# Attention with turned gate rows, interleaved statistics, and another order of exponentials, weighings and residuals

## The diff under test

Gate and logit rows are transposed in full with the identity, and VectorE then adds the four quads in a reduction; before, a product with a folding matrix did both. The gate bias moves into ScalarE's copy. The head norm works on the unscaled variance (the normalizer's square times 1e-5 in place of 1e-5), which drops a reciprocal and some products. Chains of dependent small operations become generators whose steps stand between larger operations. The orders in the slots change.

```diff
 class Chain:
+    def mark(self, ins):              # count, but don't wait
+        self.n += 1
+        ins.then_inc(self.sem, 1)
+        return self.n
+    def past(self, mark):             # wait for a counted one
+        self.engine.wait_ge(self.sem, self.turn * self.per_turn + mark)
...
 def fold_gates(b):        # turn_logits alike, with logit_rows and TURN + 1
-                    ins = T.matmul(gates_ps[:, t, :], g_rows[:, t * P:(t + 1) * P], fold[:, :], start=True, stop=True)
+                    ins = T.transpose(PS[:, GATE, t * P:(t + 1) * P], g_rows[:, t * P:(t + 1) * P], ident[:, :])
...
 TensorE slot:
                 when(front, turn_front, 3)
+                when(front, turn_front, 4)
                 when(last, turn_back, 0, spread)
-                when(front, turn_front, 4)
                 when(front, turn_front, 5)
...
 ScalarE slot:
-                when(last, copy_back, 0, False)
                 when(front, copy_front, 3)
                 when(front, copy_front, 4)
+                when(last, copy_back, 0, False)
...
                 when(last, copy_back, 2, False)
+                when(back, seed_heads, chain)
                 when(b, exponentials, 1)
-                when(back, seed_heads, chain)
+                when(ahead, seed_front, chain)
                 when(last, copy_back, 3, False)
-                when(ahead, seed_front, chain)
                 when(b, copy_head, 0)
+                when(b, exponentials, 2)
                 when(back, normalise_heads, 0)
                 when(front, copy_gates)
-                when(b, exponentials, 2)
                 when(b, copy_head, 1)
+                when(front, softplus, chain)
                 when(last, copy_router)
-                when(front, softplus, chain)
+                when(b, exponentials, 3)
                 when(back, normalise_heads, 1)
-                when(b, exponentials, 3)
...
 VectorE:
             def row_stats(kind, src, chain):
+                seen = []
                 for t in range(ST):
-                    ins = V.bn_stats(stats[kind][:, t, :], src[:, t, :])
-                chain(ins)
...
+                    seen.append(chain.mark(V.bn_stats(stats[kind][:, t, :], src[:, t, :])))
+                    if t > 0:
+                        chain.past(seen[t - 1])
+                        V.bn_aggr(mean_and_var(kind)[:, t - 1, :], stats[kind][:, t - 1, :])
...
-            def gates_first(b, chain):
+            def gates_first(b, heads_of, chain):
                 dve.wait_ge(gates_turned, at(b, 1, 1))
-                chain(V.tensor_tensor(g_pre[:, :, :], gates_ps, bias, ALU.add))
+                last = chain.mark(V.tensor_reduce(g_pre[:, :, :], quads(GATE, GR), AX.X, ALU.add))
+                when(heads_of, head_stats, 0)
                 f = g_pre[:, :, 0:NH]
+                chain.past(last)
                 V.scalar_tensor_tensor(g_t[:, :, :], f, -1.0, f, ALU.mult, ALU.max).then_inc(abs_made, 1)
...
+            def both_stats(back, ahead, chain):
+                parts = back_parts(back, chain) if there(back) else iter(())
...
+                for t in range(ST):
+                    seen.append(chain.mark(V.bn_stats(stats[0][:, t, :], x_front[:, t, :])))
+                    next(parts, None)
...
 VectorE slot:
                 when(b, weigh, 0)
-                when(back, back_stats, chain)
-                when(ahead, front_stats, chain)
+                both_stats(back, ahead, chain)
...
-                when(back, back_norm, chain)
-                when(b, weigh, 1)
+                front_newton = newton_parts(0, ahead, ST, chain) if there(ahead) else iter(())
+                if there(b):
+                    weigh(b, 1, front_newton)
...
                 when(back, residual, 0, chain)
-                when(front, gates_first, chain)
-                when(b, head_stats, 0)
+                if there(front):
+                    gates_first(front, b, chain)
...
                 when(front, gate_maxima)
+                when(b, weigh, 3)
                 when(back, residual, 1, chain)
-                when(b, weigh, 3)
+                when(last, copy_logits)
                 when(back, second_stats, chain)
-                when(last, copy_logits)
                 when(front, gate_tops)
...
                 when(b, head_stats, 2)
-                when(b, head_stats, 3)
-                when(back, second_norm, chain)
+                back_newton = newton_parts(2, back, ST, chain) if there(back) else iter(())
+                if there(b):
+                    head_stats(b, 3, back_newton)
...
+                when(back, second_norm)
```

More of the change, by code:

```diff
@@ L53 @@
 NORM_EPS = 1e-6
+NORM_MOST = 1e15
 SCORE_SCALE = float(DH) ** -0.5
@@ L82, in __call__ @@
         self.engine.wait_ge(self.sem, self.turn * self.per_turn + self.n)
-    def closed(self):
-        assert self.n == self.per_turn, (self.sem, self.n)
+    def mark(self, ins):
[4 more added lines that the diff above has]
+        self.engine.wait_ge(self.sem, self.turn * self.per_turn + mark)
 def build(nc, x, ctx_in, g_xattn, g_ffn, w_ig, b_ig, w_fg, b_fg, ln_w, w_router, w1, b1, w2, b2, out):
@@ L139, in build @@
         zeros = sb("zeros", [P, D], F32, a_mem)
-        gate_bias = sb("gate_bias", [P, GR], F32, a_mem)
+        bias_col = sb("bias_col", [P, 1], F32, a_mem)
         not_after = sb("not_after", [P, P], F32, a_mem)
         tanh_x = sb("tanh_x", [P, 1], F32, a_mem)
+        eps_col = sb("eps_col", [P, 1], F32, a_mem)
         wrouter = sb("wrouter", [P, KT, QUAD], F32, a_mem)
         wgate = sb("wgate", [P, 2 * KT, QUAD], F32, a_mem)
-        fold = sb("fold", [P, GR], F32, a_mem)
         g_rows = sb("g_rows", [P, S], F32, a_mem)
@@ L315, in build, with quads @@
         head_ps = places[:, :, 0:VW]
-        gates_ps = PS[:, GATE, 0:ST * GR].rearrange("p (t g) -> p t g", t=ST)
+        def quads(bank, n):
+            return PS[:, bank, :].rearrange("p (t q g) -> p t g q", t=ST, q=P // QUAD)[:, :, 0:n, :]
         sums_ps = PS[:, GATE, 32:32 + ST * NH].rearrange("p (t h) -> p t h", t=ST)
         max_ps = PS[:, GATE, 64:64 + ST * NH].rearrange("p (t h) -> p t h", t=ST)
-        logit_ps = PS[:, TURN + 1, 0:ST * E].rearrange("p (t e) -> p t e", t=ST)
         def back_ps(t, spread):
@@ L482, in _ @@
             sp.dma_start(wload[NH:GR, :], w_ig).then_inc(const_in, 16)
-            sp.dma_start(gate_bias[:, 0:NH], b_fg.partition_broadcast(P)).then_inc(const_in, 16)
-            sp.dma_start(gate_bias[:, NH:GR], b_ig.partition_broadcast(P)).then_inc(const_in, 16)
+            sp.dma_start(bias_col[0:NH, :], b_fg.rearrange("(h o) -> h o", o=1)).then_inc(const_in, 16)
+            sp.dma_start(bias_col[NH:GR, :], b_ig.rearrange("(h o) -> h o", o=1)).then_inc(const_in, 16)
             sp.dma_start(rload[:, :], w_router).then_inc(const_in, 16)
@@ L585, in _ @@
                 pool.sem_inc(s, START)
+            G.memset(eps_col[:, :], LN_EPS)
+            G.memset(bias_col[:, :], 0.0)
             G.memset(zeros[:, :], 0.0).then_inc(pool_const, 1)
@@ L828, in turn_logits @@
                 for t in range(ST):
-                    ins = T.matmul(logit_ps[:, t, :], logit_rows[:, t * P:(t + 1) * P], fold[:, :], start=True, stop=True)
+                    ins = T.transpose(PS[:, TURN + 1, t * P:(t + 1) * P], logit_rows[:, t * P:(t + 1) * P], ident[:, :])
                 ins.then_inc(logits_made, 1)
@@ L1037, in seed @@
                 act.wait_ge(var_made[kind], at(b, 1, 1))
-                chain(A.activation(small[kind][:, 3, 0:n], small[kind][:, 2, 0:n], ACT.Ln))
+                if kind == 1:
+                    chain(A.activation(small[kind][:, 3, 0:n], small[kind][:, 2, 0:n], ACT.Ln))
+                else:
+                    chain(A.activation(small[kind][:, 3, 0:n], small[kind][:, 1, 0:n], ACT.Ln, bias=eps_col[:, 0:1]))
                 A.activation(small[kind][:, 3, 0:n], small[kind][:, 3, 0:n], ACT.Exp, scale=-0.5).then_inc(seed_made[kind], 1)
@@ L1085, in copy_gates @@
                 act.wait_ge(gates_made, at(b, 1, 1))
-                A.copy(g_rows[:, :], PS[:, GATE, :]).then_inc(gates_copied, 1)
+                A.activation(g_rows[:, :], PS[:, GATE, :], ACT.Identity, bias=bias_col[:, 0:1]).then_inc(gates_copied, 1)
             def normalise_heads(b, half):
@@ L1095, in normalise_heads @@
                         ins = A.activation(hs[:, t, h, 0:DH], hs[:, t, h, 0:DH], ACT.Identity,
-                                           bias=small[1][:, 8, k:k + 1], scale=small[1][:, 9, k:k + 1])
+                                           bias=small[1][:, 8, k:k + 1], scale=small[1][:, 3, k:k + 1])
                 ins.then_inc(heads_normed, 1)
@@ L1159, in _ @@
             A.preload_act_table_set("natural_log_exp_and_others")
+            act.wait_ge(pool_const, 1)
             seed_front(0, fixed)
@@ L1373, in _, with newton_parts, mean_and_var @@
             link = Chain(dve, v_setup)
-            def newton(kind, b, n, chain):
```

(141 more changed lines are left out.)

## The computation

```python
q = layernorm(x)                          # k = v = ctx
ig, fg = gin @ w_igate.T + b_ig, gin @ w_fgate.T + b_fg
log_D = where(ltr, cumsum(log_sigmoid(fg))[s] - cumsum(...)[t], -inf) + ig[t]
D = exp(log_D - max(log_D))
C = (q @ k.T / sqrt(dh)) * D
hst = (C / (max(|sum(C)|, exp(-max_log_D)) + 1e-6)) @ v
hn = (hst - mean) / sqrt(var + 1e-5) * (1 + ln_weight)     # per head
x = x + tanh(g_xattn) * hn
xf = layernorm(x)                         # then the router and the experts
gates = softmax(xf @ Wg.T); topw, topi = top_k(gates, 2)
x = x + tanh(g_ffn) * sum_k topw * (gelu(xf @ W1[e] + b1) @ W2[e] + b2)
```

## Where the time went without the edit

| | |
|---|---|
| time before, median of 3 | 1878.59 us (1877.45 to 1879.71) |
| profiled execution: time, span | 1881.53 us, 1879.8 us |
| TensorE, VectorE, ScalarE busy over the span | 95%, 69%, 59% |
| 140 to 220 us: TensorE busy in two stretches of 40 | 36.95, 37.97 us |
| 140 to 220 us: VectorE busy | 38.10, 38.10 us |
| 140 to 220 us: ScalarE busy | 30.64, 31.28 us |
| outputs of head 0 start, in steady slots | 112.55, 144.75, 176.96, 209.17, 241.38 us |

### Its profile

How to read it: one execution, slowest core, us unless ns; L and a number is a source line. 1 busy time by engine, 2 the same in 40 slices (tenths; PEclk the granted TensorE clock), 3 DMA queues, 4 the chain that set the end, 5 groups by cost and what they waited for, 6 DMA issues and landing times.

```text
span 1879.8 us, 29647 instructions
## 1 busy us (share of the span) xinstructions
PE 1783.9 (95%) x10940; PEld 1565.6 (83%) x10940; DVE 1303.8 (69%) x2954; ACT 1115.7 (59%) x2046; POOL 670.4 (36%) x493
## 2 busy tenths in 40 slices
PE   4999986689999999999999999999999999999997
PEld 3777765588888888888888889888888888888986
DVE  3799988776667665766586658665866686668652
ACT  3668767655656565655565556556655665565553
POOL 1011010225443544353435343544353335343333
PEclk8999997699999999999999999999999999999999
DMA  6365533526554655565556555655565556555544
GB/s 189 100 198 207 187 128 112 151 41 126 99 117 88 126 100 116 93 121 103 113 97 121 98 118 95 119 99 117 102 113 103 112 104 116 100 111 94 98 75 55
DMA packets 175472, 214.50 MB, mean 114 GB/s; under 512 B 18129, under 2 KB 100177, under 8 KB 174305
## 3 DMA queue, kind: packets, MB, share of 16 engines
q0 software_dynamic: 47872, 90.88, 33.1%
q1 hardware_dynamic: 127456, 121.74, 20.6%
HBM read 123.23 MB, written 89.34 MB: 113 GB/s over the span
## 4 chain that ended last, share of the span: by engine, by line
PE 85%; DVE 8%; ACT 3%; issue 2%; DMA 1%; SPq 1%; POOL 0%; POOLq 0%; DVEq 0%; ACTq 0%
PE PS L977 40%; PE PS L946 35%; PE PS L795 2%; PE PS L924 2%; PE PS L786 2%; DVE stats L1386 1%; PE PS L814 1%; DVE decay L1443 1%; PE PS L734 1%; DVE x_lo L1731 1%; DVE stats L1455 1%; DVE xn L1395 1%; DVE x_back L1498 1%; PE PS L748 1%; DVE heads L1493 1%
## 5 line engine op out<-in xcount | busy, mean ns | idle before, releaser
L655 POOL DMA_INDIRECT out_dram<-y_out,slot_row x288 | 478.0, 1660 | 829.4 <-ACT y_out L1296 723.0
L977 PE MATMUL PS<-w_hi,h_lo 128*128 128x512 f32 x2176 | 766.3, 395 | 6.6 <-DVE h_lo L1738 6.6
L946 PE MATMUL PS<-x_hi,w_hi 128*128 128x270 f32 x1792 | 518.8, 290 | 6.1 <-DVE x_lo L1731 4.2
L946 PE MATMUL PS<-x_lo,w_hi 128*128 128x270 f32 x1792 | 516.6, 288 | 0.0
L946 PE MATMUL PS<-x_hi,w_lo 128*128 128x270 f32 x1792 | 516.0, 288 | 0.0
L977 PEld LDWEIGHTS PS<-w_hi,h_lo 128*128 128x128 f32 x2176 | 409.8, 188 | 82.7 <-DVE h_lo L1738 6.1
L977 PE MATMUL PS<-w_lo,h_lo 128*128 128x512 f32 x1152 | 455.1, 395 | 0.0
L946 PEld LDWEIGHTS PS<-x_hi,w_hi 128*128 128x128 f32 x1792 | 338.3, 189 | 29.1 <-issue 4.6
L946 PEld LDWEIGHTS PS<-x_lo,w_hi 128*128 128x128 f32 x1792 | 339.7, 190 | 20.7
L946 PEld LDWEIGHTS PS<-x_hi,w_lo 128*128 128x128 f32 x1792 | 339.3, 189 | 0.0
L977 PEld LDWEIGHTS PS<-w_lo,h_lo 128*128 128x128 f32 x1152 | 217.0, 188 | 28.1
(11 more groups left out here) (192 smaller groups left out, 2208.5 us busy)
## 6 DMA issues: line engine op xcount, KB each, us to landing
w_raw<-in_L_ffn_W_dram SPq DMA_DIRECT2D x128, 256.0 KB, 3.2
w_raw<-in_L_ffn_W_dram SPq DMA_DIRECT2D x64, 512.0 KB, 4.7
x_front<-in_x_dram SPq DMA_DIRECT2D x8, 1024.0 KB, 7.3
vs<-in_ctx_dram SPq DMA_DIRECT2D x32, 256.0 KB, 5.2
maxima<-maxima_rows SPq DMA_DIRECT2D x8, 1024.0 KB, 4.7
x_back<-in_x_dram SPq DMA_DIRECT2D x8, 1024.0 KB, 9.4
out_dram<-x_back SPq DMA_DIRECT2D x8, 1024.0 KB, 6.9
xn_rows<-xn SPq DMA_DIRECT2D x8, 1024.0 KB, 8.2
```

Of the source, the lines that this page charges most:

```text
L655: G.indirect_dma_start(out=out[:, :], out_offset=bass.IndirectOffsetOnAxis(ap=slot_row[0:n, at_rows:at_rows + 1], axis=0), in_=y_out[lanes ...
L946: ins = T.matmul(product_at(k, i), w[:, slot, a, kt * P:(kt + 1) * P], v[:, side, x, kt, :], start=(kt == 0 and n == 0), stop=(kt == 1 and ...
L977: ins = T.matmul(PS[:, YB + u % 2, :], rows, w[:, pair % 4, j, :], start=(i == 0 and n == 0), stop=(i == 3 and n == len(terms) - 1))
```

## Forecast, written ahead of the run

The prediction took a ring of TensorE and VectorE in attention, 32.21 us a batch, as the bound. It summed +1.3 us for some six slots, +8, less 4 for the last slots and tail, to 1883 us, range 1870 to 1894.

## Measured

The edit hardly moved the run time (+0.42%).

The changed kernel takes 1887.24 us (median of 5 runs, 1886.14 to 1888.28) against 1879.22 us; the ratio is 1.0042 with a 95% interval of 1.003 to 1.0055. It is slower by 8 us. TensorE and VectorE have less to do, ScalarE hardly more, and the time still rises.

A forecast was written before the change was run, and what follows sets the result against it.

The forecast's parts named there:

- the third weighing: Attention slot, VectorE: weighing head 3 before the second residual exposes the wait for its scores; 2.4 to 2.5 us lost a slot.
- the savings: Attention ring: TensorE's closed hole, fewer gate operations and shorter statistics and Newton chains shorten it by 1.8 us in sum.
- the sum: Whole kernel: +1.3 us for each of some six slots, +8, less 4 for last slots and tail; +4 us, 1883.
- The ring: Steady attention slots: TensorE and VectorE pass work to each other, 32.21 us a batch, which sets the slot's length.
- The exponentials of head 1 and the softplus: Attention slot: VectorE waits for both, behind head seeds on ScalarE and head statistics; up to another 1 us a slot.
- the closed hole of TensorE: TensorE, between the first back turn and the fifth front turn: 1.15 us closes since the front copies go first.
- the cheaper gate turns: TensorE, gate columns in the ring: four transposes in place of eight fold products save 0.35 us.
- the shorter chains: VectorE, statistics and Newton steps in the ring: a shorter chain saves 0.3 us.
- The last slots and the tail: Two last attention slots and tail: VectorE works alone, so the saved operations count; 4 us off.
- The expert stage: Behind attention, bound by TensorE: takes over any shift at its start one for one.
- The other side: Attention slots: score wait absorbed, VectorE's saved 2 us show fully over eight slots, 1865; faster by over 0.2% had chance 0.25.

## Looking back

### Why the prediction was right in its direction, and half as large as the loss

The prediction forecast 1883 us and a slower kernel; it took 1887.24. The main cause of the outcome is the new order of three things in a slot (the round of one batch through the attention stage, 32.21 us before): the exponentials of head 2 ahead of the first half of the head norms (1.82 us a slot), and the exponentials and the weighing of head 3 ahead of the second half and its residual (1.65 us a slot). With both put back the slot fell from 34.08 to 30.62 us, and the kernel took 1866.94 us, 0.61% less than the kernel before. The rest of the change, taken together, is a gain of 1.59 us a slot, which the orders turned into a loss of 1.87. Of the whole time the first order put back alone gave 6.4 us and the two of head 3 alone 11.5, by the ratios to the kernel before.

That the direction was right was in part luck. The prediction's net loss came from the place of the third weighing, priced above the savings. With only the exponentials of head 2 put back, the changed kernel took 1880.67 us, a ratio of 1.0008 with an interval of 0.9998 to 1.0017: level with the kernel before. What made it slower than that was an order that the sum didn't price.

- The ring. The prediction said that TensorE and VectorE pass the work round, from the first back turn (the first transposes of the second norm) to the turned gates and from the scan to the second norm, and that a slot is as long as this ring. That was right for the kernel before, and also for the changed kernel with the exponentials of head 2 put back, whose slot of 32.26 us the chain fills with TensorE and VectorE but for one copy of 0.59 us. It said net 0.6 us longer for this ring; that run measured 0.05 longer. The path was not right for the changed kernel as it stands, whose chain stays on ScalarE for some 9 us of a slot (180.08 to 189.21), and with all three put back the chain holds no work of TensorE: another ring, of VectorE and ScalarE, is the longer one there.
- The third weighing. The prediction said 2.4 to 2.5 us a slot, since VectorE would have to wait for scores that the residual had hidden. The wait is there (1.96 us ahead of the weighing, none in the kernel before), and in the ring that the prediction summed up the size is near: with only the exponentials of head 2 put back, the chain shows 2.34 us for it. But putting the weighing and its exponentials back gave only 1.65 us a slot, the weighing alone 0.61, since the ring over ScalarE then set the length. With the weighing alone put back, the residual waited 1.53 us for head norms that stood behind the exponentials of head 3. One delay had covered the other, and the sum, which looked at VectorE's order alone, couldn't see that. In the kernel before, the same two moves cost more than the prediction's sum, 3.10 us a slot (35.31 us); there TensorE also waited 3.12 us for the copy of the logits, and its granted clock fell to 0.50 in each slot.
- The step that failed: ScalarE was left out of the ring. The prediction allowed up to 1 us a slot for ScalarE, for the exponentials of head 1 behind the head seeds (first values for the roots of the head norms) and for the softplus (part of the gates), and never priced the exponentials of head 2 ahead of the head norms, though the diff shows the move. These exponentials end at 185.55 us, their mask at 186.39, and they are first used at 192.84, over 6 us later; the head norms that wait behind them end at 188.63, and VectorE has already waited 1.54 us for those, TensorE 1.29 us for the gate copy behind them. With this one order put back a slot fell by 1.82 us and the kernel took 1880.67 us; in the kernel before, the same move alone costs 0.74 us a slot and 0.23% of the time. The Trainium skill, "PSUM — Partial Sum Buffer", section "Engine vs sequencer instructions", says that the queues of ScalarE, VectorE and GpSimd are strictly first in, first out. The trace agrees: on ScalarE, 1.80 us of work that isn't needed for 6 us stood ahead of work that two engines waited for.
- The exponentials of head 1 and the softplus. Their waits came as forecast, 1.17 and 0.53 us on VectorE. They don't explain the loss against the kernel before: both are still there, at the same length, in the run of 1866.94 us, where a slot is 30.62 us. The chain of that run does pass over the seeds and the exponentials of head 1; whether moving the seeds back would shorten that slot further was not tried, nor were the other moves of the change singly.
- The savings. The prediction put 1.8 us on the ring from the closed hole of TensorE, the cheaper gate turns and the shorter chains; measured as a whole, with the orders back, 1.59 us a slot. Since another ring sets that slot, 1.59 is the least that this ring can have saved. With only the exponentials of head 2 put back, where this ring does set the slot, it saved 2.29 us: 2.34 of the weighing less 0.05. The chains show some 0.9 of it for the hole (1.15 forecast), 0.35 for the gate turns (0.35), 0.46 for statistics and Newton steps up to the second norm (0.3), and 0.50 for the residual, which the prediction left out. No run took these terms apart.
- The last slots and the tail. The prediction took 4 us off for them. The slot before the last batch got 1.5 us longer (39.29 against 37.79), and the way from there to the table that opens the expert stage stayed the same (76.96 against 76.89). TensorE's granted clock from 270 to 295 us, around that last slot, was 0.73 against 0.80 before; its share in the 1.5 us was not separated. The gain came at the start instead, 1.66 us until the third batch's outputs. This missed term alone turns +8 into +4, and with it gone the sum would have come to the measured 8 us for the wrong reasons: a ring that measured level, and waits for ScalarE other than the ones that cost.
- The expert stage. That it would take over a shift at its start one for one held nearly: from its table to the end of the span it took 1523.9 us before and 1522.4 in the changed kernel, and the table came 7.2 us later.
- The other side, that the wait for scores would be absorbed because VectorE comes late to it anyway, did not happen: VectorE stood idle for 1.96 us ahead of the weighing. Its time is also summed wrongly: 2 us in each of eight slots are 16, which gives 1863 us and not 1865.

### What to carry to other kernels

When the order of an engine's program changes, take each moved operation and note when its result is first used and who waits for what now stands behind it; an operation that is done 6 us before its use has no business ahead of one that two engines wait for. Follow the ring over all engines, not only over the two that are busiest: ScalarE was busy for some 30 of 40 us and still set the length of a slot. And when several order moves come in with a saving, test them one by one and together, for here a gain of 1.59 us and a loss of 3.46 came as one change, and one half of a pair put back gave 0.61 us where the pair gave 1.65.

### What was not expected of the hardware

TensorE's clock can fall after short waits, in some slots and not in others. With the exponentials of head 2 put back, the clock granted to TensorE fell in two slots from 1.00 to 0.50 (from 2.4 to 1.2 GHz). These are windows of that run (length, busy us of TensorE, its weight loads, VectorE, ScalarE, GpSimd, then the granted clock, DMA share and GB/s), and two lines of TensorE's timeline in them:

```profile
170.00:172.00 2.00, 1.02 (x8) 0.86 (x8) 2.00 (x8) 1.87 (x5) 0.77 (x1) 1.00 1.08 401
172.00:174.00 2.00, 1.67 (x9) 1.63 (x9) 2.00 (x9) 1.33 (x3) 0.00 (x0) 0.64 1.08 399
174.00:176.00 2.00, 2.00 (x11) 2.00 (x11) 1.93 (x9) 1.22 (x3) 0.00 (x0) 0.51 1.01 379
```

```profile
170.98 0.66 PE L823 MATMUL PS<-ident,xn 128*128 128x128 f32 x4 [1.43 <-DVE xn L1421]
...
173.15 1.92 PE L743 MATMUL PS<-ident,vs 128*128 128x128 f32 x8
```

TensorE had waited 1.43 us for the second norm and 0.33 to 0.55 us at three places around it, and then the eight transposes took 1.92 us, where the changed kernel at the full clock shows 1.04 for them:

```profile
177.29 1.04 PE L743 MATMUL PS<-ident,vs 128*128 128x128 f32 x8
```

The slot that holds the fall took 33.7 us against 32.26. The changed kernel, whose first back turn waits as long (1.43 to 1.44 us), shows such a fall in two slots of five, for some 3.4 us each; this is one of its windows:

```profile
142.00:144.00 2.00, 2.00 (x10) 1.72 (x10) 2.00 (x9) 1.29 (x3) 0.00 (x0) 0.50 1.05 381
```

So four of the ten first back turns that came after this wait in the two runs were followed by a fall. In the steady slots of the kernel before, of that kernel with the exponentials of head 2 ahead, and of the changed kernel with the third weighing put back (alone, with its exponentials, or with those of head 2 as well), the first back turn waits only 0.3 us, and none of these 20 was followed by one. No run changed the wait alone, so that it brings the fall is not shown. Where the fall came, it went with up to another 1.5 us a slot.
